# Padding the last group of a one-hot matmul chain from 32 to 128 output rows

## The diff under test

The table TB gets 56 lanes instead of 50; the six new ones are set to zero once, at the start. Every group then has 128 output rows, and the groups are taken in their natural order. The counts of matmuls, columns and parts stay. The one-hot rows are unchanged.

```diff
-        TB = sb("TB", [P, PARTS, J * F], bf16)
+        TB = sb("TB", [P, PARTS, NG * LANES * F], bf16)
...
-                for n, g in enumerate((0, NG - 1, *range(1, NG - 1))):
-                    w = min(LANES, J - g * LANES) * F
+                for g in range(NG):
                     for part in range(PARTS):
-                        ins = pe.matmul(PS[0:w, 2048 + (q % 3) * 512:2048 + (q % 3) * 512 + QW],
-                                        TB[:, part, g * LANES * F:g * LANES * F + w], OH[L][i][:, g, at:at + QW],
-                                        start=n == 0 and part == 0, stop=n == NG - 1 and part == PARTS - 1)
+                        ins = pe.matmul(PS[:, 2048 + (q % 3) * 512:2048 + (q % 3) * 512 + QW],
+                                        TB[:, part, g * LANES * F:(g + 1) * LANES * F], OH[L][i][:, g, at:at + QW],
+                                        start=g == 0 and part == 0, stop=g == NG - 1 and part == PARTS - 1)
...
+            link(v.memset(TB[:, :, J * F:], 0.0))
...
-                link(v.tensor_copy(TB[:, 0, :], h0))
-                link(v.tensor_tensor(t1, h0, TB[:, 0, :], ALU.subtract))
+                link(v.tensor_copy(TB[:, 0, 0:J * F], h0))
+                link(v.tensor_tensor(t1, h0, TB[:, 0, 0:J * F], ALU.subtract))
...
```

More of the change, by code:

```diff
@@ L1456, in picked @@
                 t2 = tmp2[:, :, :].rearrange("p j f -> p (j f)")
-                link(v.tensor_copy(TB[:, 0, :], h0))
-                link(v.tensor_tensor(t1, h0, TB[:, 0, :], ALU.subtract))
-                link(v.tensor_copy(TB[:, 1, :], t1))
-                link(v.tensor_tensor(t2, t1, TB[:, 1, :], ALU.subtract))
-                v.tensor_copy(TB[:, 2, :], t2).then_inc(S("n_tb"), 1)
+                link(v.tensor_copy(TB[:, 0, 0:J * F], h0))
+                link(v.tensor_tensor(t1, h0, TB[:, 0, 0:J * F], ALU.subtract))
+                link(v.tensor_copy(TB[:, 1, 0:J * F], t1))
+                link(v.tensor_tensor(t2, t1, TB[:, 1, 0:J * F], ALU.subtract))
+                v.tensor_copy(TB[:, 2, 0:J * F], t2).then_inc(S("n_tb"), 1)
                 one_hot(0, 0, 0, 0, 0, NG)
```

## What the kernel has to compute

```python
def gcn_conv(x, W, b, src, dst, n_nodes):
    h = x @ W
    ones = jnp.ones(dst.shape[0], dtype=h.dtype)
    deg = jax.ops.segment_sum(ones, dst, num_segments=n_nodes)
    dinv = jnp.where(deg > 0, jax.lax.rsqrt(deg), 0.0)
    norm = dinv[src] * dinv[dst]
    msgs = h[src] * norm[:, None]
    out = jax.ops.segment_sum(msgs, dst, num_segments=n_nodes)
    return out + b
...
h = jnp.maximum(_layernorm(x, axis=-1), 0.0)
x = x + _L0_gnn_ref(h, edge_index, ...)      # two gcn_conv: "conv1", "conv2"
x = x + _L1_gnn_ref(...)                     # attention: "soft", not touched
x = x + _L2_gnn_ref(...)                     # relations: "rel",  h[src] again
x = x + _L3_gnn_ref(...)                     # edge network: "nn", x[src] again
```

## Where the time went without the edit

| | before |
|---|---|
| median of 3 runs | 10487.75 us (10487.04 to 10494.15) |
| the profiled execution's own time | 10485.69 us |
| its span in the profile | 10482.2 us |
| TensorE busy with matmuls | 7697.7 us (73%), 34167 matmuls |
| of these the picks' (L876) | 4102.2 us, 17325 matmuls |
| median of one pick matmul | 374 ns |
| VectorE busy | 7480.8 us (71%) |
| GpSimd busy | 8040.9 us (77%) |
| chain that ended last | GpSimd 37%, issue 22%, TensorE 19% (L876 11%), VectorE 14% |

### Profiler output for the unedited kernel

One profiled execution on the slowest core, in us unless ns is written; L12 is line 12 of the kernel. 1 busy time (PEld: TensorE's weight loads), 2 busy tenths in 40 slices (PEclk: granted clock), 3 DMA queues, 4 the chain that ended last, 5 costly groups with the idle time before them and its releaser, 6 DMA issues.

```text
span 10482.2 us, 126613 instructions
## 1 busy us (share of the span) xinstructions
PE 7697.7 (73%) x34167; PEld 3938.2 (38%) x34167; DVE 7480.8 (71%) x13704; ACT 2810.4 (27%) x12100; POOL 8040.9 (77%) x5375
## 2 busy tenths in 40 slices
PE   0899984999964666666666666617999993988884
PEld 0455542555532223322222222203555552444442
DVE  2556551444437999999999999974888872777774
ACT  0111111000005666666666666602000000000000
POOL 4788885777767888888888888753888884888887
PEclk6999996999987888887888888857999995988886
DMA  1333331222214666666666666635222221333331
GB/s 36 96 93 99 96 85 31 63 64 64 64 35 122 192 192 191 191 191 191 189 191 190 190 190 189 190 97 188 77 77 77 77 68 41 90 91 92 91 89 44
DMA packets 501017, 1210.69 MB, mean 115 GB/s; under 512 B 244715, under 2 KB 281743, under 8 KB 480135
## 3 DMA queue, kind: packets, MB, share of 16 engines
q1 hardware_dynamic: 241732, 983.55, 28.9%
q0 software_dynamic: 223712, 118.77, 9.2%
q10 hardware_dynamic: 35440, 106.85, 3.2%
HBM read 415.09 MB, written 787.23 MB: 115 GB/s over the span
## 4 chain that ended last, share of the span: by engine, by line
POOL 37%; issue 22%; PE 19%; DVE 14%; ACT 3%; DMA 2%; DVEq 1%; SPq 1%; ACTq 0%; POOLq 0%
POOL arena L513 37%; PE PS L876 11%; DVE arena L1525 4%; DVE arena L1579 4%; PE PS L1010 3%; PE PS L1011 3%; DVE arena L1529 3%; ACT arena L726 2%; DVE arena L1561 2%; PE PS L898 2%; DMA d_rel<-arena 1%; DVE arena L1539 1%; DVEq L1519 1%; DMA d_nn<-arena 0%; SPq L310 0%
## 5 line engine op out<-in xcount | busy, mean ns | idle before, releaser
L876 PE MATMUL PS<-arena,TB 125*128 125x500 bf16 (+1 forms) x17325 | 4102.2, 384 | 140.2 <-DVE arena L1275 138.3
L513 POOL DMA_INDIRECT arena<-d_feat,srci x1650 | 3064.6, 1857 | 557.8 <-issue 496.2
L513 POOL DMA_INDIRECT arena<-d_h,srci x1584 | 2026.2, 1279 | 697.6 <-issue 472.5
L876 PEld LDWEIGHTS PS<-arena,TB 125*128 125x128 bf16 (+1 forms) x17325 | 1570.0, 100 | 2363.7 <-issue 986.2
L726 ACT ACTIVATE arena<-PS,arena 125x32 f32<-125x32 f32 x10560 | 1928.6, 526 | 44.4 <-DMA arena<-d_feat,srci 44.4
L1286 DVE SCALAR_TENSOR_TENSOR arena<-arena,lane,PS 128x500 f32<-128x500 f16 x825 | 598.1, 725 | 1554.5 <-PE PS L876 1059.1
L1010 PE MATMUL PS<-arena,ident 125*125 125x512 f32 x1650 | 1087.8, 747 | 804.1 <-DVE arena L1529 802.5
L513 POOL DMA_INDIRECT arena<-d_rel,irel x858 | 1216.4, 1418 | 422.0 <-issue 261.2
L513 POOL DMA_INDIRECT arena<-d_nn,srci x858 | 1215.9, 1417 | 351.3 <-issue 261.0
L1275 DVE TENSOR_SCALAR arena<-arena,lane 125x1500 bf16<-125x1500 f16 (+1 forms) x1848 | 1188.5, 701 | 187.4 <-PE PS L876 71.8
L1561 DVE SCALAR_TENSOR_TENSOR arena<-arena 125x512 f32<-125x512 f32 x1485 | 1100.8, 741 | 0.3
(11 more groups left out here) (262 smaller groups left out, 5722.0 us busy)
## 6 DMA issues: line engine op xcount, KB each, us to landing
d_soft_den<-arena SPq DMA_DIRECT2D x330, 560.0 KB
d_soft_num<-arena SPq DMA_DIRECT2D x330, 560.0 KB
d_soft_max<-arena SPq DMA_DIRECT2D x165, 1120.0 KB
arena<-d_pick SPq DMA_DIRECT2D x99, 750.0 KB
arena<-d_lane SPq DMA_DIRECT2D x99, 750.0 KB
d_x<-arena ACTq DMA_DIRECT2D x165, 241.7 KB
arena<-d_x SPq DMA_DIRECT2D x165, 241.7 KB
d_rel<-arena SPq DMA_DIRECT2D x50, 669.4 KB
```

The costliest lines, as they stand in the source:

```text
L513: gp.indirect_dma_start(out=dst, out_offset=None, in_=table, in_offset=bass.IndirectOffsetOnAxis(ap=index, axis=0)).then_inc(S(sem), 16)
L876: ins = pe.matmul(PS[0:w, 2048 + (q % 3) * 512:2048 + (q % 3) * 512 + QW], TB[:, part, g * LANES * F:g * LANES * F + w], OH[L][i][:, g, at ...
```

## Timing with the edit

New time over old: 0.9962, so close to no change.

| | before | after |
|---|---|---|
| median, 9 runs each | 10495.19 us (10487.04 to 10501.73) | 10457.96 us (10446.08 to 10465.42) |
| ratio of the times | | 0.9962, 95% interval 0.9953 to 0.9970 |
| the profiled execution | 10485.69 us | 10465.42 us |
| conv1, first to last start of a pick's matmul | 1311.1 us | 1331.3 us |
| conv2 | 1261.0 us | 1212.9 us |

The kernel is 37 us faster, which is 0.38%. With the further runs of before the baseline came out at 10495 us instead of 10488. The two profiled executions are only 20 us apart. The one of after is the slowest of its nine runs, so the profiles tell where time moved, and the timed runs how much.

What follows compares the result with a forecast made beforehand. The prediction took TensorE's picks to bound conv2 and gathers the other layers. It took 53 us for conv2 and perhaps 5 us for first blocks off 10488: 10430 us, 8 times in 10 between 10414 and 10455.

Steps and rivals of the forecast that it cites:

- What a switch of width costs: In a second-layer pick on TensorE: without both switches 4.42 us instead of 4.65, 0.23 us less.
- the width and not the order: Rival in the picks: the 0.41 us gaps belong to group order or bank, no gain; within 0.2% had chance 0.10.
- conv2 turns it into time: Second layer: TensorE's picks are 81.1% of the chain, GpSimd has slack; 1.6 us less per block, 53 us over 33.
- in the first layer TensorE only gains idle time: First layer: the chain is all gathers and their issue, so a faster TensorE saves nothing there.
- the first blocks of each layer add perhaps 5 us: First blocks of each layer, where the pipeline fills and the clock is low: perhaps 5 us more gain.
- denser use of the array might lower the clock: Rival: gathers catch up, then denser array use lowers the clock a little; 10490 us or just above; within 0.2%: 0.10.

## Looking back

### Why the prediction missed its range by 3 us

The forecast was 10430 us, from 10488 less 58, with 10455 as the upper end; measured were 10457.96 us, 37 us less than before. The main cause of the gain is the second graph layer, conv2: there TensorE sets the pace, and each of its picks, a chain of 21 matmuls, got 0.21 us shorter without the two switches of output width. Direction and main mechanism were right. The step that failed is the one that took the first layer, conv1, for indifferent to a faster TensorE; two terms of the sum were also too large.

- **What a switch of width costs: right, a little too large.** The forecast was 0.23 us a pick, from the pace inside a pick of one width (0.2105 us a matmul) against the whole pick (4.65 us). Measured was 0.21 us: twenty starts went from 4.42 to 4.21 us. The individual starts show it: in the pick of before the two steps at the switches took 0.303 and 0.307 us and the two behind them 0.221 us, all others 0.21. After, all took 0.21. The whole pick has one more step, the handover to the next kind of matmul. It took 0.23 us before and after, and the forecast counted its 0.02 us above the pace as part of the switches. The Trainium skill, TensorEngine Tiling (Array Packing), Key Properties, says that changing the tiling mode drains TensorE; the longer steps of the trace, 0.30 instead of 0.21 us, fit that, but no run shows whether a change between 128 and 32 output rows is a change of tiling mode. With all rows wide and the old order of the groups kept, the kernel took 10459.97 us against 10497.73 before, so it was the width and not the order.
- **conv2 turns it into time: right.** In this layer one pick follows the other on TensorE. Forecast was 33 blocks x 1.6 = 53 us. Measured was 38.2 to 36.7 us a block and 1261.0 to 1212.9 us for the layer, 48 us. With the uniform width in conv2 alone the kernel took 10451.37 us against 10497.73 before, 46 us less (29 to 59).
- **That in the first layer TensorE only gains idle time: the step that failed.** With the uniform width in conv1 alone the kernel took 10507.10 us, 9 us more than before (ratio 1.0010, 1.0001 to 1.0019). conv1 lasts as long as GpSimd takes to issue its gathers, the indirect DMAs that fetch one column of rows each, and their time is not fixed. It varies with the operations of VectorE that they meet, and VectorE's timing follows TensorE's. The same 844 gathers took 1084.4 us before and 1109.0 us after. Sorted by what VectorE was doing, 21 us of the 24.6 us more lie beside its scans, the running sums along the edges (6.4 us above the undisturbed time before, 27.6 us after), and 8 us beside one subtraction of its edge split, with 3 us less beside the one-hot comparisons. This is a sorting; no run shrinks the scans. When the edge split, ten operations of VectorE a block, was shrunk to one column, the gathers took 1078.2 us with the uniform width and 1078.4 us with the switches. So the split costs conv1 up to 31 us, and without it the width makes no difference to the gathers.
- **That the first blocks of each layer add perhaps 5 us: not found.** In the last layer, nn, the time was 1431.6 us before and 1432.6 us after. In the third, rel, it was 1437.2 us after, and with its switches kept and only conv2 or conv1 changed 1432.8 and 1434.8 us, against 1446.7 in the profile of before: scatter, no gain. Why nothing of it arrived, no run shows; both layers go by their gathers, as conv1 does.
- **The baseline.** It was 10488 us in three runs and 10495 us in nine. Of the 28 us between forecast and measurement 7 are this, 9 the loss in conv1, 5 the smaller gain in conv2, 5 the first blocks that gave nothing, and 2 are left over. The miss of 3 us is smaller than the 7 us by which the baseline moved: from 10488 us the same gain of 37 us would have ended at 10451 us, inside the range. That the range was missed at all is thus in part luck; that the gain was 37 us, with an interval of 31 to 49, and not 58 is not.
- **That denser use of the array might lower the clock, the forecast's rival.** The granted clock of the whole execution was 0.846 before and 0.840 after, and it fell in conv1 (0.95 to 0.92) and not in conv2 (1.00 in both). With the split shrunk it was 0.93 with the uniform width and 0.97 with the switches, and the gathers took the same time.

What stays open is the exact rule by which TensorE's pace sets the stretch. Twice as many waits of the scans for gathered rows went with the longer gathers (10 before, 20 after), but with four switches a pick there were 7 and conv1 still took 1324.2 us. The loss in conv1 is sized only roughly, at 1 to 20 us. Two executions with the same code in conv1 took 1311.1 and 1324.6 us, and the stretch between conv2's last and rel's first pick, which no kernel changes, took 4163.6 to 4175.3 us in the eight profiles, so a single profile cannot size an effect of 9 us.

### What to carry to other kernels

In a chain of short matmuls keep one output width throughout; padding 32 rows with zeros to 128 costs nothing per matmul, and here it gave back 0.21 us in every pick of 21. Count the gain only where TensorE's picks follow each other in the chain of waits: of 167 us less matmul time 37 reached the end. Where GpSimd issues gathers and sets the pace, its time per gather need not be constant, as it was not here: price a change of any other engine's pace by what it does to those gathers, and take more than one profile before sizing it.

### What the runs showed of the hardware

- A gather issue of GpSimd took 1.21 or 1.22 us in each of the 209 of conv1's 858 gathers, in the profile of before, that met no operation of VectorE. Of the 649 that met one, 204 took over 1.25 us, up to 3.33 us.
- I sorted the 858 by the operation that VectorE was in 0.85 us after each gather's start. 377 found it idle, and only 12 of them took over 1.3 us. Of the 180 that found it in a one-hot comparison (L1275, bf16 out) 112 did, and of the 32 in the reduction of the split (L1259) all 32.
- The Trainium skill, SBUF — State Buffer, Who interferes with whom, says that `copy`, `cast` and `tensor_scalar` can hold, in their two-port modes, the port pair that VectorE shares with GpSimd, and that `tensor_reduce` never does on trn2. For the one-hot comparisons, a `tensor_scalar`, the trace fits that. But none of the 30 gathers that were beside a bf16 copy of the split (L1250, L1254) took over 1.22 us. Beside L1259, a reduction, the trace shows a stretch each time, 0.4 us on average. These gathers had begun beside the operation ahead of it (L1258, a `tensor_tensor`), and neither operation was tried alone, so which part of that stretch of work causes it is open.
- At the lower clock the two idle stretches of the load queue at a switch are twice as long: 0.81 and 0.82 us in the pick that begins at 1522.54 us in the trace of before, at a granted clock of 0.50 (1.2 GHz), against 0.41 us in conv2 at 1.00 (2.4 GHz).
- A shorter pick on TensorE made the kernel slower where the gathers set the pace, just clear of noise: 10507.10 against 10497.73 us.
